# Turning a group's maxima behind the half product of its second slot

### What is the reference?

```python
qkv = hidden_states @ Wqkv_w.T + Wqkv_b
q, k, v = (qkv[:, :, 0], qkv[:, :, 1], qkv[:, :, 2])
scores = jnp.einsum('bthd,bshd->bhts', q, k) * softmax_scale
attn = jax.nn.softmax(scores, axis=-1)
ctx = jnp.einsum('bhts,bshd->bthd', attn, v)
return ctx.reshape(b, s, d) @ out_w.T + out_b
# around it: x + attention(xn) * silu(experts(xn))
```

### What was edited?

In slot 1 of each group the transposition of the second pair of maxima (`max1`, bank 0) is issued behind the half product of that slot (`x1`, bank 1). The table of the banks' order changes with it, so that the engines that read the results count the uses in the new order. ScalarE and VectorE keep the order of their own work: they still split the maxima at the end of slot 1 and read `x1` in slot 2.

```diff
-    BANK = {"x0": 0, "max1": 0, "x1": 1, "x2": 0, "q": 1, "max0": 1, "k": 0, "x3": 1}
+    BANK = {"x0": 0, "x1": 1, "max1": 0, "x2": 0, "q": 1, "max0": 1, "k": 0, "x3": 1}
...
                     scores_for_max(g + 1, (j + 1) % 2, (s - 1) // 2, (s + 1) % 2)
+                if s in SLOT_OF_X:
+                    half_product(SLOT_OF_X[s])
                 if s == 1:
                     turn_maxima(g, 1, BANK["max1"], turn(b, j, "max1"))
-                if s in SLOT_OF_X:
-                    half_product(SLOT_OF_X[s])
```

### Where does the old version spend its time?

The page is one execution under the profiler, slowest core; times in us unless marked ns, Lnnn a source line. Parts: engine busy times, 40 slices in busy tenths (PEclk is TensorE's granted clock), DMA queues, the critical chain, the costliest instruction groups (busy, mean ns, idle before and its releaser), DMA issues.

```text
span 1517.3 us, 23337 instructions
## 1 busy us (share of the span) xinstructions
PE 1441.3 (95%) x7524; PEld 1157.9 (76%) x7524; DVE 1005.4 (66%) x1674; ACT 935.5 (62%) x1281; POOL 980.5 (65%) x590
## 2 busy tenths in 40 slices
PE   4999999998999999898999999999999999999986
PEld 3777777777888888766777777777778778778754
DVE  6866666532343222587788788788787787787785
ACT  3433334323564444377878868878777778778775
POOL 1444444445566664377778688688687787787785
PEclk9999999999999999999999999999999999999998
DMA  8244444617999996426446346356346347256243
GB/s 282 108 167 167 167 166 166 264 61 250 339 335 312 276 284 165 83 53 161 87 93 172 75 126 159 64 128 149 73 111 167 62 131 154 49 149 136 59 150 84
DMA packets 106366, 234.61 MB, mean 155 GB/s; under 512 B 19632, under 2 KB 20656, under 8 KB 101952
## 3 DMA queue, kind: packets, MB, share of 16 engines
q1 hardware_dynamic: 87344, 203.29, 45.6%
q0 software_dynamic: 18960, 30.52, 10.1%
HBM read 120.98 MB, written 61.97 MB: 121 GB/s over the span
## 4 chain that ended last, share of the span: by engine, by line
PE 83%; DVE 7%; issue 3%; ACT 3%; DMA 2%; POOL 1%; SPq 0%; POOLq 0%; DVEq 0%; ACTq 0%
PE pv L1571 13%; PE aux L1163 11%; PE gu L617 10%; PE gup L906 9%; PE mx L1549 7%; PE sc L1560 7%; PE yp L921 6%; PE aux L1173 6%; PE tp L647 5%; PE aux L1584 4%; PE tpe L894 2%; DVE neg_max L1432 2%; ACT probs L1290 1%; DVE p_hi L1395 1%; PE lgT L577 1%
## 5 line engine op out<-in xcount | busy, mean ns | idle before, releaser
L1509 POOL TENSOR_TENSOR p_lo<-probs,p_hi 128x1024 fp32r<-128x1024 f32 x256 | 623.0, 2435 | 205.8 <-DVE p_hi L1395 127.8
L1290 ACT ACTIVATE probs<-sc 128x1024 f32<-128x1024 f32 x256 | 261.8, 1023 | 115.8 <-PE sc L1560 111.6
L1432 DVE TENSOR_REDUCE neg_max<-mx 128x2 f32<-128x1024 f32 x256 | 311.3, 1216 | 11.6 <-PE mx L1549 9.8
L1395 DVE CAST p_hi<-probs 128x1024 fp32r<-128x1024 f32 x144 | 133.2, 925 | 115.3 <-ACT probs L1290 112.2
L1571 PE MATMUL pv<-p_hi,v_cols 128*96 128x512 f32 x512 | 203.8, 398 | 4.3 <-POOL p_lo L1509 4.1
L1571 PE MATMUL pv<-p_lo,v_cols 128*96 128x512 f32 x512 | 202.4, 395 | 0.0
L1549 PE MATMUL mx<-k_stack,q_stack 96*128 96x512 f32 x512 | 165.5, 404 | 10.5 <-DVE neg_max L1432 9.7
L1560 PE MATMUL sc<-q_stack,k_stack 98*128 98x512 f32 x512 | 166.0, 405 | 8.8 <-ACT probs L1290 6.1
L275 POOL DMA_INDIRECT slot_table<-entry,slot_no x128 | 128.3, 1002 | 43.4 <-issue 43.4
L788 POOL DMA_INDIRECT acc_rows<-ys,tokens x64 | 94.8, 1482 | 89.7 <-ACT ys L852 65.4
L906 PEld LDWEIGHTS gup<-xt,raw_gu 128*128 128x128 f32 x1024 | 144.0, 197 | 5.6 <-issue 2.2
(11 more groups left out here) (196 smaller groups left out, 3046.0 us busy)
## 6 DMA issues: line engine op xcount, KB each, us to landing
raw_gu<-in_W_gate_dram SPq DMA_DIRECT2D x32, 512.0 KB, 5.2
raw_gu<-in_W_up_dram SPq DMA_DIRECT2D x32, 512.0 KB, 8.0
raw_dn<-in_W_down_dram SPq DMA_DIRECT2D x32, 512.0 KB, 8.9
q_stack<-q_hi SPq DMA_DIRECT2D x128, 128.0 KB, 3.2
k_stack<-k_hi SPq DMA_DIRECT2D x128, 128.0 KB, 3.1
xT_hi<-xT SPq DMA_DIRECT2D x9, 1024.0 KB, 4.9
xT_lo<-xT SPq DMA_DIRECT2D x9, 1024.0 KB, 8.9
xin<-in_x_dram SPq DMA_DIRECT2D x8, 1024.0 KB, 8.5
```

Of the source, the lines that this page charges most:

```text
L1290: act.activation(probs[pair][:], sc[:], ACT.Exp, scale=SCALE).then_inc(exp_done, 1)
L1395: dve.tensor_copy(p_hi[pair][:], probs[pair][:]).then_inc(phi_done[pair], 1)
L1432: dve.tensor_reduce(neg_max[h // 2][:, h % 2, 2 * tp:2 * tp + 2], mx[:], AX.X, ALU.max, negate=True).then_inc(mx_read, 1)
L1509: pool.tensor_tensor(p_lo[pair][:], probs[pair][:], p_hi[pair][:].bitcast(F32), ALU.subtract).then_inc(plo_done, 1)
```

### What were the times without the change?

| | us |
|---|---|
| time, median of 3 | 1520.17 (1520.14 to 1520.81) |
| the profiled execution's own time | 1518.99 |
| its span | 1517.3 |
| TensorE busy | 1441.3 (95%) |
| VectorE busy | 1005.4 (66%) |
| ScalarE busy | 935.5 (62%) |
| GpSimd busy | 980.5 (65%) |

### What happened to the run time?

Change in run time: +2.1%.

| | before | after |
|---|---|---|
| time, median | 1520.49 us (1520.14 to 1522.56) | 1552.93 us (1549.19 to 1553.61) |
| the profiled execution's own time | 1518.99 us | 1552.82 us |
| its span | 1517.3 us | 1551.1 us |

The kernel got slower: the ratio is 1.0209, with a 95% interval of 1.0197 to 1.0221.

What follows compares the result with a forecast made beforehand. TensorE, busy for 95% of the span, was taken to set the time. A gain of 8 to 9 us less some 2.5 us given back left about 6 us: 1514.0 us, range 1509.5 to 1519.0.

Steps and rivals of the forecast that it cites:

- The removed wait: Transposition in each group's second slot: behind the half product it waits for nothing, saving near 4 us over some 24 groups.
- The gain: Second slot: near 4 us, 3.6 us of gate waits, perhaps 1 us of issue gaps, together 8 to 9 us.
- What is given back: Behind the second half product: VectorE, nearly late for TensorE there, takes in the later maxima; some 2.5 us lost.
- the late maxima: Transposed maxima come about 1.3 us later, so ScalarE and VectorE take them just ahead of the next exponentials.
- the rival named: Low part's DMA lands too late for fifth-slot scores: 1.7 us in each of 8 batches, 14 us, ending near 1528 us.

### Why was the prediction wrong?

**The outcome.** The time went from 1520.49 to 1552.93 us (ratio 1.0209, 1.0197 to 1.0221). Forecast were 1514.0 us and a range of 1509.5 to 1519.0, with slower given 0.11.

**The main cause.** In the fourth slot of every group VectorE normalises the result of the group before by one multiplication (`norm`), and once a slot GpSimd splits off the low part of the probabilities by a subtraction (`p_lo`). The shorter second slot closed GpSimd's pause between two `p_lo`, so that `p_lo` now starts about 0.2 us before `norm` in the second and third group of a sequence (12 of 14 such groups), and `norm` takes 2.7 us instead of 0.68. The maximum that VectorE takes behind it (`neg_max`) comes late, TensorE waits up to 1.9 us for it, and then runs for a while at its lower clock. With GpSimd alone made to wait for `norm`, the changed kernel took 1516.5 us.

**The removed wait: right.** The prediction said that nothing would be waited for behind the half product. From 700 to 1500 us TensorE waited 3.6 us before, 7 times, at the transposition for the gate's multiplication; after, that wait is gone, and the transposition stands in the chain with 0.11 us, as forecast:

```profile
...
998.52 0.11 PE aux L1538
998.63 0.48 PE sc L1560 x2
...
```

**The gain: right, in size too.** The sum gave 8 to 9 us for the removed wait and the better overlap. Over the 16 groups of four whole sequences, the second and third slots (from the start of one slot's scores to the next's) took 111.6 us before and 107.0 us after. That is 4.6 us, and 9 us for all eight sequences, an estimate from these four. The loss came later in the groups.

**What is given back: the step that failed.** The prediction took 2.5 us off for the whole run, because "VectorE is nearly late for TensorE there already". Over the four sequences the remaining slots gave back 28.6 us. The prediction priced a delay of VectorE as that delay itself. But on the kernel before, delaying `norm` by 0.26 us, with TensorE's order untouched, cost 22 us. The price hangs on who starts first, `norm` or `p_lo`: in the kernel before they started together at 1023.04 us in the third group, with `p_lo` stretched from 2.40 to 2.94 us. In the last sequence `p_lo` was already 0.06 us ahead (1458.84 and 1458.90 us): `norm` took 2.86 us, TensorE waited 1.87 us, and its clock fell to half for some 3 us. Both stood in the trace beforehand. A VectorE and a GpSimd instruction that start together, one of them longer than elsewhere, were the warning that wasn't read.

Even with the collision out of the way the term was too small. With GpSimd made to wait for `norm`, the four sequences took 434.44 us against 435.85: of the gain of 4.6 us, 3.1 were given back, more than the 2.5 taken off for all eight. The whole kernel took 1516.5 us, a ratio of 0.9976 (0.9965 to 0.9988), or 3.6 us against 1520.05. This is the worth of the change and of GpSimd's wait together, and part of it is the collision in the last sequence of the kernel before, which is milder with both (`norm` 1.36 us).

Nor was it the late maxima, as the prediction supposed, that used up VectorE's margin. With the maxima turned both at the old and at the new place, so that they came behind the half product but the second slot had its old length, the kernel took 1521.18 us (ratio 1.0004, 0.9994 to 1.0013). The gain itself did it. From GpSimd's `p_lo` of the second slot to `norm` in the fourth it is 6.9 us before and after, but ScalarE's exponentials of the fourth slot, which follow TensorE, now start 2.4 us ahead of `norm`, against 1.7 us (second group) and 2.2 us (third group) before. So the input of the next `p_lo` is there sooner, the pause in front of it is gone, and it starts ahead of `norm`.

**What holds `norm` up.** The runs show that `norm` lasts until 0.55 us behind the end of a `p_lo` that began first, that a `p_lo` which starts with it or 0.13 us later is stretched instead (2.94 us, 2.81 us), and that VectorE's instructions with an input in PSUM are untouched (a mean of 1.22 us for `neg_max` and 0.42 us for the multiplication of a half product, before and after). The 0.8 us of the first and fourth groups are the same hold-up, cut short: at 1048.53 us `norm` met the last 0.25 us of a `p_lo` and took 0.81 us. The Trainium skill, "SBUF — State Buffer", section "SBUF: two separate sides", says that VectorE and GpSimd share a pair of ports as an exclusive lock: a VectorE instruction with two SBUF inputs and a GpSimd instruction that reads SBUF exclude one another for the whole instruction, and the one that starts first goes on. By that rule `norm`, whose inputs are both in SBUF, must wait out a `p_lo` of 2.4 us; the traces agree, with 2.75 us from its start to its end against 0.68.

**TensorE's clock: not in the prediction at all.** Over four sequences TensorE idled 12.5 us more and was busy 11.5 us more for the same 2210 matmuls, with a granted clock of 0.97 against 1.00. From 1004 to 1009 us, ahead of one such drop, TensorE was busy for 3.07 us. About half of the loss came this way.

**The DMA: the rival named didn't come about.** The strongest way to the other side was said to be the maxima's DMA landing too late for the fifth slot, at 14 us. TensorE's scores waited 2.2 us for it in all from 700 to 1540 us, against 1.3 us from 700 to 1500 us in the kernel before.

### What carries over to other kernels?

Before shortening a stretch of the leading engine, look at pairs of VectorE and GpSimd instructions that both work in SBUF and start close together: if the gain turns their order round, the loser's whole wait is paid, here 2 us for a shift of 0.2 to 0.7 us, and the clock may fall behind it. Read the duration of one instruction group by group and compare it between kernels; an instruction that is 0.68 us in one group and 2.7 us in another, on the same shapes, was for the most part waiting here, not computing. The cure can be a wait (GpSimd behind the short VectorE instruction) or another order (the instruction that may be held up placed behind the one that TensorE needs).

### What did the hardware show that was not expected?

- A VectorE instruction that is held up by GpSimd shows as busy and not as idle: `norm` has 41.9 us of busy time for 25 instructions after and 19.3 us for 26 before, with 0.0 us of idle time in front in both. The list of waits names only the last link, `neg_max`.
- Single waits of 1.5 to 1.9 us in an otherwise busy TensorE went with drops of the granted clock to 0.50, for some 3 us. In the changed kernel 8 of the 12 long `norm` had one behind them. The length of the wait didn't decide it: a drop followed one of 1.53 us, and from 1124 to 1130 us, behind one of 1.91 us, the clock stayed at 1.00.
- VectorE's own cast of the probabilities is held up in the same way: in the third slot it takes 1.77 us after (at 1000.35 us), where GpSimd's addition of 1.30 us starts 0.08 us earlier, and 0.68 us where it runs alone.
- One VectorE multiplication cut into five costs little by itself: 0.68 us instead of 0.42.
